# Two edges instead of four innermost in the one-hot tiles of an edge count that runs between convolution matmuls

## Chip, cores and metric

The kernel runs on one core of one Trainium2 chip. The metric is the device time of one execution in microseconds (us). Before the change it is 5633.63 us, the median of 3 runs (5628.16 to 5641.66). The profiler recorded one more execution, of 5639.85 us.

## What is computed

The reference is one layer of a network on x of shape (8, 256, 32, 32), in float32. Cut to what matters here:

```python
x = x + conv_attention(_ln_c(x))     # q, k, v = 3x3 convolutions 256 -> 256, GELU; 8 heads, 1024 tokens
t = _to_tokens(x)                    # 8192 tokens of 256
t = t + graph_moe(_ln_t(t), edge_index)   # edge_index: (2, 1048576) int32, node numbers 0..65535
# in graph_moe: every edge src -> dst adds to dst's softmax sums; then 4 experts, the best 2 of them used
```

The graph has 65,536 nodes, but only 8,192 tokens are there, and indices beyond the array fall on its last row. So an edge whose source is beyond the last token (and most are) reads the same row for its source: the kernel only has to know how many of them reach each destination. That is the **count**: a histogram of 1,048,576 edges over the 8,192 destinations.

## The kernel before

Five stages follow one another, with a barrier between them: `project_and_sort` (the three convolutions, and beside them the count), `attend`, `mix`, `route`, `experts`. The change touches the first alone.

**The convolutions.** For pass p = 0, 1, 2 (queries, keys, values) and image b = 0..7, PE makes eight *groups* g of 18 matmuls each (L401; stationary 128x128, moving 128x512, both split in a high and a low part, so three products for each of six slices). Each group leaves its sum in one of four PSUM tiles `ps_conv`. DVE (`combine`, L539 to L560) turns them into output lines: it does nothing for groups 0 and 1 (ACT copies those, L683), two operations each for groups 2 and 3 (L548, L549), one for groups 4 and 5 (L553), and one with two statistics operations for groups 6 and 7 (L555, L559). Pass 0 also normalises the input of the next image: mean and variance on PE (L340, L348), centring, a reciprocal of 6.5 us and a product on DVE (L474, L480, L483), squares and a square root on ACT, and forming the transformed input v on POOL (L291, L299), which the later passes load back from DRAM instead. Between images DVE aggregates the statistics (L593), reads the fields of the next edges (`parse`, L439 to L459, eleven operations), and after PE's two tiny matmuls (L356, L360) forms the scale and bias of the last image (`deviation` L487, `affine` L496).

**The count.** Edges are split into a high part (dst / 128, 64 bins, L454) and a low part (dst mod 128, 128 bins, L455). A *block* is 16 edges on each of the 128 partitions. For each block DVE makes two bf16 one-hot tiles (`one_hot`, L461 to L469, both at L466): `hot_hi` of 16 x 64 and `hot_lo` of 16 x 128 elements per partition, by comparing a ramp of bin numbers with the edges' fields. The ramp is a tile [128, 128, RUN], made once at L597, which holds each bin number RUN times. Then PE (`count`, L363 to L369) runs 8 matmuls: each takes two slices of edges, 2 x 64 columns of `hot_hi` as the stationary and 2 x 128 columns of `hot_lo` as the moving operand, and adds the product to the one PSUM tile `ps_count`. The tiles' layout is [partition, 16 / RUN, bins, RUN], so that the edges e of a run are innermost:

```python
for c in range(0, SUB // RUN, 2):          # L366
    for e in range(RUN):                   # L367
        pe.matmul(ps_count[:], hot_hi[k % HOTS][:, c:c + 2, :, e]..., hot_lo[k % HOTS][:, c:c + 2, :, e]..., ...)
shape = [P, SUB // RUN, bins, RUN]         # L465
dve.tensor_tensor(tile[at % HOTS][:], ramp[:, 0:bins, :]...,          # bins x RUN in a row, again for each q
                  of[:, cols].rearrange("p (q e) -> p q e", e=RUN).unsqueeze(2)..., ALU.is_equal)   # RUN edges, again for each bin
```

With RUN = 4 a matmul's neighbouring columns are 4 elements, 8 bytes, apart.

**The order** is written out by hand. Pass 0 has 2 blocks in each group, passes 1 and 2 have 3 (`PER_GROUP`), which is 16 and 24 blocks for an image and 512 in all. PE puts `count` behind the 4th, 10th and 16th convolution matmul of a group (L403), and waits there until the block's tiles are made (semaphore `hot`). DVE makes the blocks of group g + 1 before it combines group g (`period`, from L562), so the first blocks of an image stand behind the last combine of the image before and behind `parse`, and those of group 1 behind `deviation`. There are HOTS = 4 pairs of tiles: DVE waits for PE to have counted the block four before (semaphore `counted`). SP loads and stores the operands; none of its transfers reads the one-hots.

Of the kernel before, what the change touches and what calls it, by code (L numbers as in the profile page):

```python
# [62 lines left out]
def project_and_sort(nc, x, weights, gains, shifts, qk_high, qk_low, vals, v_rows, key_rows, edges, counts):  # L63
# [5 lines left out]
    ROWS, COLS2 = IH + 2, IW // 2  # L69
    VW = CT * ROWS * COLS2  # L70
    EDGE_COLS = edges.shape[1] // P
    SUB, RUN, HOTS = 16, 4, 4
    PER_GROUP = (2, 3, 3)
    WIDTH = [SUB * n * GROUPS for n in PER_GROUP]
    FIRST = [B * sum(WIDTH[:p]) for p in range(PASSES)]
# [1927 lines left out]
def build(nc, x4, x3, conv, gains, shifts, table, w_out, b_out, w_gat, att_src, att_dst, b_gat, gamma, beta,  # L2003
          w1, b1, w2, b2, edges, out):

    def dram(name, shape):
        return nc.dram_tensor(name, shape, F32, kind="Internal").ap()

    HE = w_gat.shape[1]
    H = att_src.shape[1]  # L2010
    qk_high, qk_low = (dram(n, (2, B, C, N)) for n in ("qk_high", "qk_low"))
    vals, x_mid, tokens = (dram(n, (B, C, N)) for n in ("vals", "x_mid", "tokens"))
    raw_hi, raw_lo = (dram(n, (B, C, N)) for n in ("raw_hi", "raw_lo"))
    v_rows = dram("v_rows", (B, 2, 4, P, CT * (IH + 2) * IW // 2))
    key_rows = dram("key_rows", (P, edges.shape[1] // P))
    raw_sums, shares = (dram(n, (B, HEADS, N)) for n in ("raw_sums", "shares"))
    node_rows = dram("node_rows", (M, H + HE))
    state_rows = dram("state_rows", (8, M + P, 3 * H + HE))
    gates = dram("gates", (w1.shape[0], M))
    with ExitStack() as ctx:  # L2020
        counts = ctx.enter_context(nc.sbuf_tensor("counts", [P, HI], F32))
        project_and_sort(nc, x4, conv, gains, shifts, qk_high, qk_low, vals, v_rows, key_rows, edges, counts)
        attend(nc, qk_high, qk_low, vals, table, raw_hi, raw_lo, raw_sums)
        keys = ctx.enter_context(nc.sbuf_tensor("keys", [P, edges.shape[1] // P], F32))
        features = ctx.enter_context(nc.sbuf_tensor("features", [P, HI, HE], F32))
        mix(nc, raw_hi, raw_lo, raw_sums, shares, key_rows, keys, x3, w_out, b_out, w_gat, x_mid, tokens, features)
        route(nc, features, counts, keys, att_src, att_dst, b_gat, gamma, beta, node_rows, state_rows, gates)
    experts(nc, tokens, x_mid, gates.rearrange("e (b n) -> e b n", b=B), w1, b1, w2, b2, out)
# [43 lines left out]
```

## Time and profile before

| what | value |
|---|---|
| median of 3 runs | 5633.63 us (5628.16 to 5641.66) |
| profiled execution: its own time, its span | 5639.85 us, 5638.1 us |
| busy of the span: PE, DVE, POOL, ACT | 4455.1, 3873.8, 2118.8, 1759.8 us |
| mean granted TensorE clock | 0.882 of 2.4 GHz |
| `project_and_sort` | 0 to 2165 us |
| `attend`, `mix`, `route`, `experts` end at about | 3545, 3860, 4870, 5638 us |

The stage that holds the change takes 2165 of 5638.1 us. The profile gives busy time for each engine; PE's matmuls (PE) and its weight loads (PEld) have rows of their own. A matmul's duration in a row reaches from its start to its modelled end and overlaps the next one's, so the pace of a stream is read from the distance of starts. A granted clock of 1.0 is 2.4 GHz, 0.5 is 1.2 GHz. DVE operations also overlap a little at their ends.

### The profile page before, as it was taken

The page shows a single profiled execution, that of the slowest core. Times are in us where ns is not written, and L with a number is a line of the kernel's source. Part 1 is how long each engine was busy: PE and PEld are TensorE (multiplying, and loading weights), DVE is VectorE, ACT ScalarE, POOL GpSimd, SP SyncE. Part 2 cuts the span into 40 slices and gives each one's busy share as a digit, 9 for nine tenths or more (in the row PEclk, how much of TensorE's full clock was granted, in tenths as well). Part 3 has the DMA queues.
Part 4 walks back from the last instruction along what each step waited for, and adds up shares of the span by engine and source line. Part 5 has one row for each costly group of instructions (what it writes and reads, how often), then busy time and mean ns, then how long its engine had stood idle before and what let it go on. Part 6 is the DMA issues. An engine that isn't in the chain of part 4 may idle for free. (4 is left out here: it accounts for less than half of the span.)

```text
span 5638.1 us, 60012 instructions
## 1 busy us (share of the span) xinstructions
PE 4455.1 (79%) x18694; PEld 3014.8 (53%) x18694; DVE 3873.8 (69%) x4924; ACT 1759.8 (31%) x2097; POOL 2118.8 (38%) x1441
## 2 busy tenths in 40 slices
PE   6888889898898987999999999563444441599999
PEld 3555555555555554555555555242444441377777
DVE  7778776666766666787777777456878886455555
ACT  1212211011100002888888888210000000244444
POOL 3233200000000003999989998321656663000000
PEclk8989999999999998999999999775666665799999
DMA  2222222222211212222222221652000002211121
GB/s 99 76 106 95 101 87 82 71 89 100 79 70 64 74 61 60 56 67 65 67 68 61 68 58 42 205 173 78 9 8 8 9 8 57 79 55 54 49 50 44
DMA packets 218615, 387.66 MB, mean 69 GB/s; under 512 B 92825, under 2 KB 113565, under 8 KB 217501
## 3 DMA queue, kind: packets, MB, share of 16 engines
q1 hardware_dynamic: 188960, 353.26, 20.4%
q0 software_dynamic: 16384, 6.65, 1.3%
q10 hardware_dynamic: 13056, 25.17, 1.2%
q8 instruction: 101, 1.65, 0.1%
q14 instruction: 114, 0.93, 0.1%
HBM read 249.53 MB, written 134.91 MB: 68 GB/s over the span
## 5 line engine op out<-in xcount | busy, mean ns | idle before, releaser
L368 PE MATMUL project_ps_count<-project_hot_lo,project_hot_hi 128*128 128x256 bf16 x4096 | 1030.0, 408 | 255.7 <-DVE project_hot_lo L466 255.7
L931 POOL TENSOR_TENSOR attend_prob_lo<-attend_prob,attend_prob_hi 128x1024 fp32r<-128x1024 f32 x448 | 1066.3, 2403 | 92.3 <-PE attend_ps_o L1062 77.7
L368 PEld LDWEIGHTS project_ps_count<-project_hot_lo,project_hot_hi 128*128 128x128 bf16 x4096 | 437.5, 119 | 743.2 <-DVE project_hot_lo L466 289.8
L1111 DVE CUSTOM_DVE_ANT_0 attend_spill<-attend_ring,attend_bias 128x1024 bf16<-128x1024 f32 x512 | 624.2, 1221 | 274.9 <-PE attend_ring L1000 213.9
L466 DVE TENSOR_TENSOR project_hot_lo<-project_ramp,project_lo 128x2048 bf16<-128x2048 bf16 x512 | 683.3, 1335 | 0.0
L401 PE MATMUL project_ps_conv<-project_v_lo,project_u_hi 128*128 128x512 f32 x1152 | 574.3, 499 | 0.0
L1124 DVE TENSOR_TENSOR attend_arg<-attend_ring,attend_bias 128x1024 f32<-128x1024 f32 x384 | 468.7, 1221 | 21.6 <-PE attend_ring L1034 18.7
L1182 ACT ACTIVATE attend_prob_hi<-attend_prob 128x1024 fp32r<-128x1024 f32 x448 | 475.3, 1061 | 15.2 <-PE attend_ps_o L1062 0.6
L401 PE MATMUL project_ps_conv<-project_v_hi,project_u_hi 128*128 128x512 f32 x1152 | 477.7, 415 | 0.1
L305 POOL TENSOR_TENSOR project_results<-project_results 128x2048 fp32r<-128x2048 f32 x16 | 83.3, 5207 | 1045.7 <-ACT project_results L651 1045.7
L1176 ACT ACTIVATE attend_prob<-attend_arg 128x1024 f32<-128x1024 f32 x384 | 405.9, 1058 | 224.0 <-DVE attend_arg L1124 203.0
L401 PE MATMUL project_ps_conv<-project_v_hi,project_u_lo 128*128 128x512 f32 x1152 | 471.8, 410 | 0.0
L466 DVE TENSOR_TENSOR project_hot_hi<-project_ramp,project_hi 128x1024 bf16<-128x1024 bf16 x512 | 409.0, 799 | 79.8 <-PE project_ps_count L368 79.8
L683 ACT ACTIVATE project_m<-project_ps_conv 128x512 f32<-128x512 f32 x48 | 28.7, 598 | 1374.6 <-PE project_ps_conv L401 1374.6
L1034 PE MATMUL attend_ring<-attend_q,attend_k 98*128 98x512 f32 x1024 | 358.4, 411 | 49.4 <-ACT attend_prob L1176 45.5
L1000 PE MATMUL attend_ring<-attend_k,attend_q 96*128 96x512 f32 x1024 | 354.9, 430 | 28.7 <-DMA attend_k<-qk_high 18.1
L1062 PE MATMUL attend_ps_o<-attend_prob_hi,attend_vt 128*65 128x512 f32 x896 | 361.8, 404 | 2.4 <-POOL attend_prob_lo L931 1.5
L1542 DVE TENSOR_TENSOR experts_gated<-experts_hid,experts_gate_all 128x512 f32<-128x512 f32 x256 | 199.8, 785 | 235.8 <-ACT experts_hid L1510 229.2
L1062 PE MATMUL attend_ps_o<-attend_prob_lo,attend_vt 128*65 128x512 f32 x896 | 353.7, 395 | 0.0
L1766 PE MATMUL route_ps_best<-route_differ,route_ident_b 128*128 128x512 bf16 x168 | 89.4, 532 | 323.3 <-DMA route_src_row<-node_rows,route_src_i 215.9
L1443 POOL CAST experts_tok_high<-experts_tok 128x1024 fp32r<-128x1024 f32 x16 | 19.5, 1222 | 761.3 <-DMA experts_gate_all<-gates 761.0
L401 PEld LDWEIGHTS project_ps_conv<-project_v_lo,project_u_hi 128*128 128x128 f32 x1152 | 237.5, 206 | 88.0 <-issue 1.7
(292 smaller groups left out, 8243.0 us busy)
## 6 DMA issues: line engine op xcount, KB each, us to landing
project_v_hi<-v_rows SPq DMA_DIRECT2D x64, 544.0 KB, 3.8
project_v_lo<-v_rows SPq DMA_DIRECT2D x64, 544.0 KB, 4.7
v_rows<-project_v_hi SPq DMA_DIRECT2D x32, 544.0 KB, 2.7
v_rows<-project_v_lo SPq DMA_DIRECT2D x32, 544.0 KB, 3.7
qk_high<-project_results SPq DMA_DIRECT2D x16, 1024.0 KB, 4.0
qk_low<-project_results SPq DMA_DIRECT2D x16, 1024.0 KB, 4.0
attend_q<-qk_high SPq DMA_DIRECT2D x128, 128.0 KB, 2.5
attend_k<-qk_high SPq DMA_DIRECT2D x128, 128.0 KB, 2.8
```

The costliest lines, as they stand in the source:

```text
L368: mm = pe.matmul(ps_count[:], hot_hi[k % HOTS][:, c:c + 2, :, e].rearrange("p q h -> p (q h)"), hot_lo[k % HOTS][:, c:c + 2, :, e].rearran ...
L401: mm = pe.matmul(ps_conv[g % 4][:], u[:, k, c, r, o * P:(o + 1) * P], v[:, k, at:at + HALF], start=n == 0, stop=n == 17)
L466: op = dve.tensor_tensor(tile[at % HOTS][:], ramp[:, 0:bins, :].unsqueeze(1).to_broadcast(shape), of[:, cols].rearrange("p (q e) -> p q e" ...
L931: pool.tensor_tensor(prob_lo[r][:], prob[r][:], prob_hi[r][:].bitcast(F32), ALU.subtract).then_inc(l_ready, 1)
L1000: mm = pe.matmul(buf[:, half, :], q4[j][0:KROWS, t * P:(t + 1) * P], k4[j][0:KROWS, half * HALF:(half + 1) * HALF], start=True, stop=True)
L1034: mm = pe.matmul(buf[:, half, :], k4[j][:, t * P:(t + 1) * P], q4[j][:, cols], start=True, stop=t not in ON_PE)
L1062: mm = pe.matmul(ps_o[half][:], left[:, t, :], right[:, half * HALF:(half + 1) * HALF], start=t == 0 and k == 0, stop=t == TILES - 1 and k ...
L1111: dve.tensor_tensor_reduce(spill[n % 2][:], buf[:].rearrange("p a b -> p (a b)"), bias[u // B % 2][:, t * P:t * P + N], -1.0, BIG, ALU.add ...
L1124: dve.tensor_tensor(arg[k % ARGS][:], buf[:].rearrange("p a b -> p (a b)"), bias[u // B % 2][:, t * P:t * P + N], ALU.add).then_inc(t_adde ...
L1176: act.activation(prob[r][:], src, ACT.Exp).then_inc(e_ready, 1)
L1182: act.activation(prob_hi[r][:], prob[r][:], ACT.Copy).then_inc(h_ready, 1)
L1542: dve.tensor_tensor(gated[:, t, :], hid[:, t, :], gate_all[i][:, e, :], ALU.mult).then_inc(h_gated, 1)
```

## The change

RUN becomes 2. The tiles keep their size (16 x 64 and 16 x 128 bf16 elements), but their layout becomes [partition, 8, bins, 2]: two edges innermost, and eight runs instead of four. A matmul's neighbouring columns are then 2 elements, 4 bytes, apart. The loops at L366 and L367 go over 4 x 2 instead of 2 x 4, again 8 matmuls of 128 x 256 columns for each block. The ramp holds each bin number twice instead of four times, and DVE's edge operand repeats 2 values for each bin before it goes on instead of 4.

```diff
-    SUB, RUN, HOTS = 16, 4, 4
+    SUB, RUN, HOTS = 16, 2, 4
```

## Rows read from the trace of the kernel before

**Rows 1.** Busy time by stretch: us, PE, PEld, DVE, ACT, POOL (x instructions), clock, DMA.
```profile
0.00:2165.00 2165.00, 1880.21 (x7773) 1172.84 (x7773) 1481.95 (x1828) 273.55 (x257) 264.34 (x87) 0.93 0.22 82
```
**Rows 2.** DVE at L593, once per image: min/median/max ns, first and last start.
```profile
L593 DVE BATCH_NORM_AGGREGATE project_mv<-project_stats x24: 255/264/265, 140.1 to 2165.0; 128x2 f32<-128x24 f32 x24
```
**Rows 3.** Waits, 665 to 2165 us: who waited for whom, us in total, times, longest.
```profile
PE project_ps_count L368 <- DVE project_hot_lo L466: 155.8, 35, 8.8
...
DVE project_results L555 <- PE project_ps_conv L401: 160.1, 34, 7.6
...
DVE project_hot_hi L466 <- PE project_ps_count L368: 79.8, 83, 1.4
```
**Rows 4.** PE in time order, pass 1, full clock: start us, duration us, instruction.
```profile
1247.03 2.01 PE L368 MATMUL project_ps_count<-project_hot_lo,project_hot_hi 128*128 128x256 bf16 x8
...
1249.12 0.39 PE L401 MATMUL project_ps_conv<-project_v_hi,project_u_lo 128*128 128x512 f32 x1
1249.35 0.40 PE L401 MATMUL project_ps_conv<-project_v_hi,project_u_hi 128*128 128x512 f32 x1
...
1250.29 2.02 PE L368 MATMUL project_ps_count<-project_hot_lo,project_hot_hi 128*128 128x256 bf16 x8
```
**Rows 5.** PE in time order, start of an image, [idle before <-releaser].
```profile
1275.99 0.40 PE L401 MATMUL project_ps_conv<-project_v_hi,project_u_hi 128*128 128x512 f32 x1
1283.82 2.02 PE L368 MATMUL project_ps_count<-project_hot_lo,project_hot_hi 128*128 128x256 bf16 x8 [7.43 <-DVE project_hot_lo L466]
...
1287.34 0.63 PE L401 MATMUL project_ps_conv<-project_v_hi,project_u_lo 128*128 128x512 f32 x1
1287.77 0.63 PE L401 MATMUL project_ps_conv<-project_v_hi,project_u_hi 128*128 128x512 f32 x1
1288.20 2.04 PE L368 MATMUL project_ps_count<-project_hot_lo,project_hot_hi 128*128 128x256 bf16 x8
...
1296.38 2.02 PE L368 MATMUL project_ps_count<-project_hot_lo,project_hot_hi 128*128 128x256 bf16 x8 [1.28 <-DVE project_hot_lo L466]
```
**Rows 6.** Instructions of L368: min/median/max ns, first and last start.
```profile
L368 PEld LDWEIGHTS project_ps_count<-project_hot_lo,project_hot_hi x4096: 110/117/151, 62.3 to 2161.6; 128*128 128x128 bf16 x196
L368 PE MATMUL project_ps_count<-project_hot_lo,project_hot_hi x4096: 395/409/437, 62.3 to 2161.8; 128*128 128x256 bf16 x196
```
**Rows 7.** PE in time order, stage `route`, contiguous bf16 operand, full clock.
```profile
4310.92 0.38 PE L1766 MATMUL route_ps_best<-route_differ,route_ident_b 128*128 128x512 bf16 x1
...
4311.14 1.05 PE L1769 MATMUL route_ps_best<-route_ident,route_src_row 128*128 128x128 f32 x8
...
4312.02 0.38 PE L1766 MATMUL route_ps_best<-route_differ,route_ident_b 128*128 128x512 bf16 x1
```
**Rows 8.** DVE at L466, both tiles: min/median/max ns, first and last start.
```profile
L466 DVE TENSOR_TENSOR project_hot_hi<-project_ramp,project_hi x512: 674/683/4004, 60.4 to 2149.3; 128x1024 bf16<-128x1024 bf16 x171
L466 DVE TENSOR_TENSOR project_hot_lo<-project_ramp,project_lo x512: 1209/1217/5651, 61.0 to 2150.0; 128x2048 bf16<-128x2048 bf16 x171
```
**Rows 9.** DVE in time order, end of one image and start of the next.
```profile
1275.51 0.69 DVE L555 TENSOR_TENSOR project_results<-project_m,project_ps_conv 128x512 f32<-128x512 f32 x1 [7.65 <-PE project_ps_conv L401]
...
1281.94 0.69 DVE L466 TENSOR_TENSOR project_hot_hi<-project_ramp,project_hi 128x1024 bf16<-128x1024 bf16 x1
1282.54 1.22 DVE L466 TENSOR_TENSOR project_hot_lo<-project_ramp,project_lo 128x2048 bf16<-128x2048 bf16 x1
1283.68 0.68 DVE L466 TENSOR_TENSOR project_hot_hi<-project_ramp,project_hi 128x1024 bf16<-128x1024 bf16 x1
```
**Rows 10.** DVE in time order, an image of pass 0 (no idle between the first two).
```profile
443.14 0.69 DVE L466 TENSOR_TENSOR project_hot_hi<-project_ramp,project_hi 128x1024 bf16<-128x1024 bf16 x1
...
481.99 1.29 DVE L559 BATCH_NORM_STATS2 project_stats<-project_results 128x6 f32<-128x512 f32 x2
489.05 0.69 DVE L555 TENSOR_TENSOR project_results<-project_m,project_ps_conv 128x512 f32<-128x512 f32 x1 [5.77 <-PE project_ps_conv L401]
```
**Rows 11.** DVE groups of `route`, by shape: xcount | busy us, mean ns | idle before.
```profile
L1901 DVE TENSOR_TENSOR route_same<-route_ps_same,route_tgt_f 128x1024 f32<-128x1024 f32 x21 | 25.7, 1225 | 45.8 <-PE route_ps_same L1758 45.8
...
L1904 DVE TENSOR_TENSOR route_scratch<-route_same,route_before 128x1024 f32<-128x1024 f32 x21 | 25.6, 1219 | 0.0
...
L1947 DVE TENSOR_TENSOR route_zt<-route_tables,route_state 128x2048 f32<-128x2048 f32 x1 | 2.3, 2292 | 0.0
...
L1836 DVE TENSOR_TENSOR route_wts<-route_wts,counts 128x256 f32<-128x256 f32 x1 | 0.4, 426 | 0.7 <-ACT route_wts L1786 0.7
...
L1826 DVE TENSOR_TENSOR route_state<-route_cand,route_node 128x256 f32<-128x256 f32 x1 | 0.4, 424 | 0.0
```

## The prediction

> **What bounds the kernel now.** I read the stretches first: the stage with the count is 2165 us long, PE is busy for 1880 of it, DVE for 1482 [rows 1]. DVE's statistics operation comes once per image; 23 steps between its first and last start give (2165.0 - 140.1) / 23 = 88.0 us for an image, in every pass alike [rows 2]. Then the waits of passes 1 and 2: PE waits for DVE's one-hots 35 times, 155.8 us in all; DVE waits for PE's convolutions for 160.1 us and for free tiles for 79.8 us [rows 3]. So DVE mostly has room, and PE sets the pace but for some waits at fixed places. PE in order of time shows them. From one block's count to the next pass 3.26 us [rows 4]: the count's matmuls start (2.01 - 0.41) / 7 = 0.229 us apart (the last one's duration taken off), eight are 1.83 us, and six convolution matmuls at 0.23 us are 1.4 us. Two stalls stand at an image's start: 7.43 us before its first count and 1.28 us before its fourth [rows 5]. Check of passes 1 and 2: 24 x 3.26 = 78.2, stalls 8.7, slow convolution matmuls behind the stall about 1.2, together 88.1 us.
>
> **What a column costs.** A convolution matmul moves 512 columns, 4 bytes apart, in 0.23 us, 0.45 ns each [rows 4]. A count matmul moves 256 columns, 8 bytes apart, in 0.229 us: 0.89 ns each. The column is not slow because of the clock: behind the 7.43 us stall the clock stands at its lower level, 1.2 GHz, the convolution matmuls go from 0.23 to 0.43 us (1287.34 to 1287.77), and the group of eight counts takes 2.02 us as ever [rows 5]. At 1.2 GHz a column takes 1/1.2 = 0.83 ns; so at 2.4 GHz the count's matmuls run as if the clock were halved. What else is special in them? Not their weights: their load takes 117 ns [rows 6], and in `route` eight pairs of load and 128-column matmul pass in 4312.02 - 4311.14 = 0.88 us, 0.11 us a pair. Not bf16: a contiguous bf16 matmul of 512 columns hands over after 0.22 us, 0.43 ns each [rows 7]. What is left is the distance of columns.
>
> **Rule against row.** The Trainium skill ("SBUF — State Buffer", SBUF: two separate sides) says that SBUF is read in lines of 16 bytes and that two hits on a line are enough for full bandwidth. Bf16 elements 8 bytes apart have two hits, so by this rule they stream at full rate already, and the change would bring nothing. That is rival C below; the trace speaks against it with 0.89 ns at either level of the clock.
>
> **The change, part by part.**
> 1. *Count matmuls*, 8 x 512, same shapes. The moving columns come 4 bytes apart, as the convolution's do. Bounds for their pace: 0.11 us, the nearest row with a load and a matmul in turn, and 0.229, no change. The convolution's 0.45 ns a column gives 0.115; I take 0.12, since it is nearest in kind and the load of 117 ns just fits beside it. A block then saves 8 x 0.109 = 0.87 us, and comes every 2.39 us.
> 2. *Weight loads*: same number and columns, also closer together; beside the matmuls, nothing.
> 3. *DVE's two operations* a block, 683 and 1217 ns [rows 8], starting 0.60 and 1.14 us apart [rows 9]: 1.74 us a block. Elements, types and the order of writing stay; the edge operand now repeats one 4-byte word instead of two. Bounds: 1.74, and 3.35 us if pairs were lost (below). I take 1.74.
> 4. *Ramp*: 128 x 128 x 2 instead of x 4, once before the first image, at most a fraction of a us; nothing. No DMA, POOL or ACT instruction changes, and no wait is added.
>
> **Passes 1 and 2 (16 images).** Does DVE keep up? Per group PE would need 3 x 2.39 = 7.2 us. DVE needs 3 x 1.74 = 5.2 and at most 2.1 for the combine (0.7 and two statistics of 0.69), 7.3 in the two statistics groups, but there the groups ahead or behind have less (no blocks are made in group 7). Waits for free tiles: the third block of a group must wait for PE's last count of the group before, 0.5 us ahead of the group's end; it is done 1.6 us into the next group, which needs it at 5.7. So PE stays the bound inside an image. The stall of 7.43 us does not move: it is DVE's chain from the last convolution (1275.51) over statistics and parsing to the first one-hot at 1283.7 [rows 9], and PE waits for it however fast it counts. So does the 1.28 us. At the lower clock behind the stall the first count gains nothing and the second, where the clock rises, about half [rows 5]. So 22.5 blocks x 0.87 = 19.6 us per image, 313 us in all. The cover that made DVE free is thin then: DVE is busy for some 57 of 68 us.
>
> **Pass 0 (8 images).** There DVE has more to do and waits for POOL, which shows in operations stretched to 4 to 5.65 us [rows 8]. It works without a gap from 443.14 (blocks 6 and on) until 481.99 + 1.3 = 483.3 us, and only then waits 5.77 us for PE's last group [rows 10]. In that stretch faster counts only lengthen PE's waits. What is left is four blocks ahead of the chain (counts 0 at the low clock, 1, 2, 3: about 2.6 us) and the last group, which starts when block 14 is made and ends some 2.5 us sooner. 5 us an image, 40 us in all.
>
> **Sum.** 313 + 40 = 353 us. The profiled execution's own time is 5639.85 us (span 5638.1 and 1.75 around it), 6.2 above the median; it would come to 5287. Against the median of 5633.6: **5281 us**.
>
> Its own range. Pace 0.11: 8 x 0.119 = 0.95 a block, 22.5 x 0.95 x 16 = 343. Pace 0.16, where a load of 117 ns and a gap of 0.04 could not be hidden: 8 x 0.07 = 0.55, 199 us. Pass 0 between 1 and 9 us an image, 8 to 72. So 207 to 415 saved: 5219 to 5427.
>
> **Rivals.**
> - *A, DVE becomes the bound.* A word that is read alone, not with its neighbour, costs extra time on DVE's port. Price of a block h between 1.74 and 3.35, middle 2.55 us. An image of passes 1 and 2 is then 24h, 13.3 us of parsing, combining and statistics and about 4 of waits at the borders: 24h + 17; pass 0 loses about 12 x (h - 1.74) of its 5 us. Gain = 16 x (71 - 24h) + 8 x (5 - 12(h - 1.74)): 1343 - 480h, none from **h = 2.80 us** on. At 2.55: 119 us, 5515 us. For it: the pattern is new. Against it: L1901 holds one word for 128 elements in 1225 ns where a plain one takes 1219, and L1836 holds each word for 4 elements in 426 against 424 [rows 11].
>   The Trainium skill ("Vector Engine (DVE) Microarchitecture Reference", 5.2) gives full rate only for runs of two or more adjacent 4-byte words, 1.054 ns a column, and 1.73 with one source hopping on every element; it does not list a word read again. By that price h would be about 2.8 and the time about 5630 us, an estimate.
> - *B, slower.* DVE's operation at L466 no longer takes two elements a step, as rows of two are too short for it. A one-per-step operation of 1024 elements takes 1219 ns, one of 2048 takes 2292 [rows 11]; less the overlap of 0.08 they are 1.14 and 2.21, h = 3.35. This is beyond the point of 2.80: 1343 - 1608 = -265, **5899 us**. Against it: the inner row still has two neighbours.
> - *C, nothing.* The distance is not what slows the count: 5634 us.
> - *D, half.* The weight load sets the pace, 0.16 us: 199 + 40 = 239 saved, 5395 us.
>
> **How the numbers follow.** Forecast 0.80, D 0.06, A 0.06, B 0.04, C 0.04. Faster by over 0.2% (about what a measurement tells from no change here): forecast, D and most of A, 0.90. Same: C and a part of A, 0.05. Slower: B and a part of A, 0.05. Forecast and D hold 0.86; the range of 5220 to 5430 takes both with the ends of the unknown costs, some 8 in 10.
>
> **What would show it.** Count groups of eight from 2.01 to about 1.2 us, block to block 2.4 us; L466 still 683 and 1217 ns; images of passes 1 and 2 at 68 to 69 us, of pass 0 at 83; the first stall still 7.4 us. At the lower clock the count as slow as before. It is wrong if the group of eight stays above 1.7 us (C), if L466 grows (A, B), or if PE waits for one-hots in the middle of an image of passes 1 and 2.

## The result

With two edges innermost the kernel takes 5245.33 us, the median of 4 runs (5241.56 to 5249.11), against 5637.65 for the kernel before in 4 runs (5628.16 to 5644.14): a ratio of 0.9312, 95% interval 0.9294 to 0.9329, 392 us less. The forecast was 5281 us in a range of 5220 to 5430. The profiled execution has a span of 5239.8 us.

The instructions are the same in kind, number and order on every engine, but for the ramp, whose copy covers 256 elements instead of 512.

The first view answers to [rows 4, 5]: PE in order of time in pass 1, the end of one image and the start of the next. The columns are start us, duration us, instruction and, in brackets, the idle time before it.

```profile
1092.58 1.08 PE L368 MATMUL project_ps_count<-project_hot_lo,project_hot_hi 128*128 128x256 bf16 x8
...
1094.90 1.09 PE L368 MATMUL project_ps_count<-project_hot_lo,project_hot_hi 128*128 128x256 bf16 x8
...
1096.52 0.39 PE L401 MATMUL project_ps_conv<-project_v_lo,project_u_hi 128*128 128x512 f32 x1
1096.74 0.40 PE L401 MATMUL project_ps_conv<-project_v_hi,project_u_lo 128*128 128x512 f32 x1
...
1097.21 1.08 PE L368 MATMUL project_ps_count<-project_hot_lo,project_hot_hi 128*128 128x256 bf16 x8
...
1107.11 1.89 PE L368 MATMUL project_ps_count<-project_hot_lo,project_hot_hi 128*128 128x256 bf16 x8 [7.43 <-DVE project_hot_lo L466]
...
1109.22 0.63 PE L401 MATMUL project_ps_conv<-project_v_hi,project_u_lo 128*128 128x512 f32 x1
1109.65 0.58 PE L401 MATMUL project_ps_conv<-project_v_hi,project_u_hi 128*128 128x512 f32 x1
1110.07 0.40 PE L401 MATMUL project_ps_conv<-project_v_lo,project_u_hi 128*128 128x512 f32 x1
...
1110.77 1.08 PE L368 MATMUL project_ps_count<-project_hot_lo,project_hot_hi 128*128 128x256 bf16 x8
```

A group of eight lasts 1.08 us instead of 2.01. With 0.274 for the last one, the matmuls start (1.08 - 0.274) / 7 = 0.115 us apart instead of 0.229. From count to count pass 2.31 us (1094.90 to 1097.21) instead of 3.26. The stall at the image's start is 7.43 us as before, to the hundredth. Behind it stands the one place where the change brings next to nothing: at the lower clock the first group takes 1.89 us instead of 2.02, and the convolution matmuls are 0.43 us apart (1109.22 to 1109.65). From 1110.07 on the clock of this image is up again.

One wait is new. In the image at 1200 us DVE forms the weights of the next pass, from 1199.97 to 1208.5, before it makes one-hots again, and PE, which now comes sooner, stands still for 4.92 us in the middle of the image. It happens once in passes 1 and 2; the kernel before has no such wait (32 waits of PE for one-hots in 16 images, against 33).

```profile
1199.97 4.98 DVE L521 TENSOR_TENSOR project_front<-project_front 128x1536 f32<-128x1536 f32 x1
...
1210.33 1.89 PE L368 MATMUL project_ps_count<-project_hot_lo,project_hot_hi 128*128 128x256 bf16 x8 [4.92 <-DVE project_hot_lo L466]
```

The next view gives the instructions of L368 and L466 with min/median/max in ns, first and last start. It answers to [rows 6, 8].

```profile
L368 PEld LDWEIGHTS project_ps_count<-project_hot_lo,project_hot_hi x4096: 96/97/149, 61.4 to 1777.0; 128*128 128x128 bf16 x196
L368 PE MATMUL project_ps_count<-project_hot_lo,project_hot_hi x4096: 273/274/437, 61.4 to 1777.1; 128*128 128x256 bf16 x196
```
```profile
L466 DVE TENSOR_TENSOR project_hot_hi<-project_ramp,project_hi x512: 670/686/3915, 59.5 to 1768.2; 128x1024 bf16<-128x1024 bf16 x171
L466 DVE TENSOR_TENSOR project_hot_lo<-project_ramp,project_lo x512: 1206/1221/3542, 60.1 to 1768.8; 128x2048 bf16<-128x2048 bf16 x171
```

DVE makes the one-hots as fast as before: 686 and 1221 ns against 683 and 1217. The weight load fell from 117 to 97 ns.

Last comes the pace of the images, read from the start of DVE's aggregation, which comes once in each image (as [rows 2]). For each kernel there are two lines: five images inside pass 0, and 17 from the end of the last image of pass 0 to the end of pass 2. The kernel before:

```profile
L593 DVE BATCH_NORM_AGGREGATE project_mv<-project_stats x5: 263/263/264, 228.1 to 577.9; 128x2 f32<-128x24 f32 x5
L593 DVE BATCH_NORM_AGGREGATE project_mv<-project_stats x17: 255/264/265, 746.0 to 2165.0; 128x2 f32<-128x24 f32 x17
```

And the changed one:

```profile
L593 DVE BATCH_NORM_AGGREGATE project_mv<-project_stats x5: 262/264/265, 211.7 to 546.1; 128x2 f32<-128x24 f32 x5
L593 DVE BATCH_NORM_AGGREGATE project_mv<-project_stats x17: 256/263/265, 698.2 to 1780.1; 128x2 f32<-128x24 f32 x17
```

An image of pass 0 went from (577.9 - 228.1) / 4 = 87.5 to 83.6 us, one of passes 1 and 2 from (2165.0 - 746.0) / 16 = 88.7 to 67.6 us. In the two profiles the stage ends 385 us earlier (2165.0 and 1780.1): pass 0 is 746.0 - 698.2 = 48 us shorter, passes 1 and 2 the other 337. The other stages take 3473.1 and 3459.7 us; over the nine profiles of experiments that follow, this remainder lies between 3452 and 3479 us, so these 13 us are scatter.

### The profile page after: what moved, and what is told of

Same layout as the page of the kernel before. It is cut to its first block and busy times, and to the rows that moved or that the text cites. A ratio compares the mean times of both kernels' runs of the same rounds, so it can differ in the third digit from the quotient of the medians.

```text
span 5239.8 us, 60012 instructions
## 1 busy us (share of the span) xinstructions
PE 4007.1 (76%) x18694; PEld 2890.4 (55%) x18694; DVE 3870.1 (74%) x4924; ACT 1759.2 (34%) x2097; POOL 2127.6 (41%) x1441
## 5 line engine op out<-in xcount | busy, mean ns | idle before, releaser
L1111 DVE CUSTOM_DVE_ANT_0 attend_spill<-attend_ring,attend_bias 128x1024 bf16<-128x1024 f32 x512 | 624.3, 1221 | 275.5 <-PE attend_ring L1000 214.6
L368 PE MATMUL project_ps_count<-project_hot_lo,project_hot_hi 128*128 128x256 bf16 x4096 | 595.1, 289 | 302.6 <-DVE project_hot_lo L466 302.6
L466 DVE TENSOR_TENSOR project_hot_lo<-project_ramp,project_lo 128x2048 bf16<-128x2048 bf16 x512 | 683.2, 1334 | 0.0
L368 PEld LDWEIGHTS project_ps_count<-project_hot_lo,project_hot_hi 128*128 128x128 bf16 x4096 | 372.5, 101 | 529.2 <-DVE project_hot_lo L466 349.3
L401 PE MATMUL project_ps_conv<-project_v_lo,project_u_hi 128*128 128x512 f32 x1152 | 520.1, 451 | 0.0
L1124 DVE TENSOR_TENSOR attend_arg<-attend_ring,attend_bias 128x1024 f32<-128x1024 f32 x384 | 468.7, 1221 | 21.7 <-PE attend_ring L1034 18.9
L466 DVE TENSOR_TENSOR project_hot_hi<-project_ramp,project_hi 128x1024 bf16<-128x1024 bf16 x512 | 424.0, 828 | 0.0
L1542 DVE TENSOR_TENSOR experts_gated<-experts_hid,experts_gate_all 128x512 f32<-128x512 f32 x256 | 183.8, 722 | 227.4 <-ACT experts_hid L1510 220.1
```

The lines of the kernel that those rows point to most:

```text
L368: mm = pe.matmul(ps_count[:], hot_hi[k % HOTS][:, c:c + 2, :, e].rearrange("p q h -> p (q h)"), hot_lo[k % HOTS][:, c:c + 2, :, e].rearran ...
L401: mm = pe.matmul(ps_conv[g % 4][:], u[:, k, c, r, o * P:(o + 1) * P], v[:, k, at:at + HALF], start=n == 0, stop=n == 17)
L466: op = dve.tensor_tensor(tile[at % HOTS][:], ramp[:, 0:bins, :].unsqueeze(1).to_broadcast(shape), of[:, cols].rearrange("p (q e) -> p q e" ...
L1111: dve.tensor_tensor_reduce(spill[n % 2][:], buf[:].rearrange("p a b -> p (a b)"), bias[u // B % 2][:, t * P:t * P + N], -1.0, BIG, ALU.add ...
L1124: dve.tensor_tensor(arg[k % ARGS][:], buf[:].rearrange("p a b -> p (a b)"), bias[u // B % 2][:, t * P:t * P + N], ALU.add).then_inc(t_adde ...
```

## Which operand's distance it is

The forecast put the gain on the moving operand's columns. Both operands changed their distance, so two kernels change one each. The first gives `hot_lo` alone (moving) two edges innermost, the second `hot_hi` alone (stationary). Each tile gets a ramp of its own; the slices are chosen so that the same edges meet.

```diff
-    SUB, RUN, HOTS = 16, 2, 4
+    SUB, RUN_HI, RUN_LO, HOTS = 16, 4, 2, 4
...
-                        for e in range(RUN):
-                            mm = pe.matmul(ps_count[:], hot_hi[k % HOTS][:, c:c + 2, :, e]...,
-                                           hot_lo[k % HOTS][:, c:c + 2, :, e]...,
+                    def pair(tile, r, edge):
+                        q, step = edge // r, 4 // r
+                        return tile[:, q:q + step + 1:step, :, edge % r]
+                    for c in range(0, SUB, 8):
+                        for e in range(4):
+                            mm = pe.matmul(ps_count[:], pair(hot_hi[k % HOTS], RUN_HI, c + e),
+                                           pair(hot_lo[k % HOTS], RUN_LO, c + e),
```

> Only hot_lo (the moving operand of the count) has two edges innermost, its columns 4 bytes apart; hot_hi (the stationary operand) keeps four, 8 bytes apart. Theory of the moving distance: the count's matmuls start 0.115 us apart as with the whole change, the group of eight lasts 1.08 us, the weight load stays at 117 ns as before, and the time is within 10 us of the changed kernel's 5245 us. Rival, the stationary operand's distance sets the pace: group of 2.01 us, 5638 us. A load of 117 ns that just fails to fit beside the matmul would give a pace between 0.12 and 0.16 us and 5255 to 5400 us.

Measured: 5254.29 us (5245.41 to 5265.2), ratio to the kernel before 0.9325 (0.9298 to 0.9351). The whole change had 0.9312.

The second:

```diff
-    SUB, RUN, HOTS = 16, 2, 4
+    SUB, RUN_HI, RUN_LO, HOTS = 16, 2, 4, 4
...
+                    for c in range(0, SUB // RUN_HI, 2):
+                        for e in range(RUN_HI):
+                            mm = pe.matmul(ps_count[:],
+                                           hot_hi[k % HOTS][:, c:c + 2, :, e].rearrange("p q h -> p (q h)"),
+                                           hot_lo[k % HOTS][:, c // 2, :, e:e + 3:2].rearrange("p l e -> p e l"),
```

> The other half alone: hot_hi has two edges innermost, hot_lo keeps four, so the moving columns stay 8 bytes apart (the edges of a pair are taken from one run, so its two halves of 128 columns start 4 bytes apart). Theory of the moving distance: nothing gained, group of 2.01 us, 5638 us within 10; the weight load falls from 117 to 97 ns and nobody notices. Rival, the stationary operand's distance sets the pace: group near 1.08 us and 5245 us.

Measured: 5632.87 us (5623.13 to 5642.98), ratio 1.0004 (0.9988 to 1.002).

PE in order of time, the kernel with only the moving operand closer:

```profile
1098.58 1.12 PE L373 MATMUL project_ps_count<-project_hot_lo,project_hot_hi 128*128 128x256 bf16 x8
...
1100.93 1.12 PE L373 MATMUL project_ps_count<-project_hot_lo,project_hot_hi 128*128 128x256 bf16 x8
```

And the one with only the stationary operand closer, at the lower clock (convolution matmuls 0.43 us apart):

```profile
1116.39 0.63 PE L403 MATMUL project_ps_conv<-project_v_hi,project_u_lo 128*128 128x512 f32 x1
1116.81 0.63 PE L403 MATMUL project_ps_conv<-project_v_hi,project_u_hi 128*128 128x512 f32 x1
1117.24 2.04 PE L369 MATMUL project_ps_count<-project_hot_lo,project_hot_hi 128*128 128x256 bf16 x8
1118.92 0.59 PE L403 MATMUL project_ps_conv<-project_v_lo,project_u_hi 128*128 128x512 f32 x1
```

The moving operand carries nearly all of the gain; the stationary one alone brings nothing. One expectation failed: the weight load was to fall to 97 ns with the stationary operand closer, but its median stayed at 117 ns there, and at 114 ns with only the moving one closer. It is 97 ns only where both are. So its duration does not follow from the stationary operand's distance alone; what else sets it is not shown.

One fine point: with only the moving one closer the group lasts 1.12 us, (1.12 - 0.277) / 7 = 0.120 us a matmul instead of 0.115. The load of 114 ns may be just long enough to show. Over 4096 matmuls that would be 20 us. In the profile an image of passes 1 and 2 takes 68.5 us instead of 67.6, which is 15 us over 16 images; but the medians of the kernels are 9 us apart and the ranges of their runs overlap, so that part isn't settled.

## How the distance is paid

Two more values of the same constant, 8 and 1, put the columns 16 and 2 bytes apart.

```diff
-    SUB, RUN, HOTS = 16, 2, 4
+    SUB, RUN, HOTS = 16, 8, 4
```

> Eight edges innermost in both tiles, columns 16 bytes apart, one in each 16 bytes. If the cost of a column grows in proportion to its distance (0.45 ns at 4 bytes, 0.89 at 8), it is 1.8 ns: a pace of 0.46 us, a group of about 3.8 us, an image of passes 1 and 2 of 88.5 + 24 x 8 x 0.228 = 132 us, and the kernel near 5638 + 16 x 44 + 8 x 22 = 6520 us. Rival, one price for every distance beyond 4 bytes: pace 0.229 us and 5638 us. By the Trainium skill (SBUF - State Buffer, two separate sides) the step from two hits on a 16-byte line to one is the only one that costs, and this would be the first slow case.

Measured: 6939.16 us (6930.11 to 6941.82), ratio 1.231 (1.2282 to 1.2339).

```diff
-    SUB, RUN, HOTS = 16, 2, 4
+    SUB, RUN, HOTS = 16, 1, 4
```

> One edge innermost: the columns lie side by side, 2 bytes apart, and DVE's edge operand holds one element for all bins. PE: pace 0.115 us as at 4 bytes, since a column costs a clock; a pace under 0.11 would say that 4 bytes still cost something. DVE: if rows of one element lose the pairing, hot_hi takes 1.22 and hot_lo 2.29 us, a block costs h = 3.35 us of DVE, DVE becomes the bound, and by the prediction's formula the kernel takes about 5638 + 265 = 5903 us. If pairing holds, h = 1.74 and 5245 us.

Measured: 5861.38 us (5850.08 to 5870.62), ratio 1.0408 (1.0383 to 1.0433).

The kernel with 16 bytes took 419 us more than foretold; the last section returns to that. PE in order of time there:

```profile
1106.43 0.39 PE L401 MATMUL project_ps_conv<-project_v_hi,project_u_lo 128*128 128x512 f32 x1
1106.66 0.40 PE L401 MATMUL project_ps_conv<-project_v_hi,project_u_hi 128*128 128x512 f32 x1
1106.90 3.85 PE L368 MATMUL project_ps_count<-project_hot_lo,project_hot_hi 128*128 128x256 bf16 x8
...
1110.97 0.63 PE L401 MATMUL project_ps_conv<-project_v_hi,project_u_lo 128*128 128x512 f32 x1
1111.40 0.63 PE L401 MATMUL project_ps_conv<-project_v_hi,project_u_hi 128*128 128x512 f32 x1
1111.83 0.63 PE L401 MATMUL project_ps_conv<-project_v_lo,project_u_hi 128*128 128x512 f32 x1
1112.25 0.63 PE L401 MATMUL project_ps_conv<-project_v_hi,project_u_lo 128*128 128x512 f32 x1
1112.68 0.59 PE L401 MATMUL project_ps_conv<-project_v_hi,project_u_hi 128*128 128x512 f32 x1
1113.11 3.86 PE L368 MATMUL project_ps_count<-project_hot_lo,project_hot_hi 128*128 128x256 bf16 x8
```

And with 2 bytes, PE and then DVE's two operations:

```profile
1100.79 1.05 PE L368 MATMUL project_ps_count<-project_hot_lo,project_hot_hi 128*128 128x256 bf16 x8 [1.49 <-DVE project_hot_lo L466]
...
1104.13 1.05 PE L368 MATMUL project_ps_count<-project_hot_lo,project_hot_hi 128*128 128x256 bf16 x8 [0.89 <-DVE project_hot_lo L466]
```
```profile
L466 DVE TENSOR_TENSOR project_hot_hi<-project_ramp,project_hi x512: 1205/1216/5566, 59.0 to 2389.2; 128x1024 bf16<-128x1024 bf16 x171
L466 DVE TENSOR_TENSOR project_hot_lo<-project_ramp,project_lo x512: 2274/2281/4629, 60.1 to 2390.3; 128x2048 bf16<-128x2048 bf16 x171
```

The pace of a matmul of 256 columns, with the last one's duration taken off each group:

| bytes between columns | us a matmul | ns a column | kernel, us |
|---|---|---|---|
| 2 | (1.05 - 0.273) / 7 = 0.111 | 0.43 | 5861 |
| 4 | 0.115 | 0.45 | 5245 |
| 8 | 0.229 | 0.89 | 5638 |
| 16 | (3.86 - 0.638) / 7 = 0.460 | 1.80 | 6939 |

From 4 bytes on the cost is in proportion to the distance: 0.45, 0.89, 1.80. The pace at 16 bytes was foretold at 0.46 us. This price does not depend on the clock: with 16 bytes the group takes 3.85 us behind convolution matmuls at the full clock (1106.90) and 3.86 at the lower one (1113.11), with 8 bytes 2.01 and 2.04. With 4 bytes it does: 1.08 us at the full clock and 1.89 at the lower one, (1.89 - 0.437) / 7 = 0.208 us a matmul or about 0.81 ns a column, which is one clock at 1.2 GHz (0.83 ns). So from 4 bytes down the array's pace of one column a clock is the bound (0.42 ns at 2.4 GHz), and at 2 bytes next to nothing is left to win. The Trainium skill ("SBUF — State Buffer", SBUF: two separate sides) has two hits on a 16-byte line as enough for full bandwidth. For this operand the runs say otherwise: 8 bytes, two hits, costs twice what 4 bytes does, and the step to 16 bytes, one hit, doubles it again. The trace of the kernel before had told that already, and the measurement decides.

At 2 bytes PE has its best pace and the kernel is slower than before the change, since DVE's operation at L466 no longer handles two elements a step: it takes 1216 and 2281 ns, close to the 1219 and 2292 of rival B, and PE now waits 1.49 and 0.89 us before a count. Rival B's formula gave +265 us for that; measured are 5861.38 - 5628.82 = +233 us (the kernel before had 5628.82 beside these four runs). So of the four values two edges innermost is the only one at which both engines are at their best rate, and that explains why going from 4 to 2 helps and on to 1 hurts.

## Who bounds an image now

If PE bounded every image, less counting would shorten every image. This kernel leaves half of the count's matmuls out, so half of the edges aren't counted; the one-hots are all made.

```diff
-                    for c in range(0, SUB // RUN, 2):
+                    for c in range(0, SUB // RUN // 2, 2):
```

> The changed kernel with 4 of the 8 count matmuls of each block left out (half the edges aren't counted); DVE makes all one-hots as before. It asks who bounds an image now. If PE's work does throughout, each block saves 4 x 0.115 = 0.46 us: 11 us for an image of passes 1 and 2, 7.4 for one of pass 0, 5245 - 235 = 5010 us. My theory: pass 0 is held by DVE and its waits for POOL (2 us an image or less), and in passes 1 and 2 DVE, busy for 57 of 67 us, takes over below about 60: 6 to 7 us an image; together 100 to 130 us, 5115 to 5145 us, and PE waits for one-hots in the middle of the images.

Measured: 5110.44 us (5104.55 to 5117.81), ratio to the kernel before 0.9064 (0.9038 to 0.9091), 135 us less than the changed kernel.

```profile
L593 DVE BATCH_NORM_AGGREGATE project_mv<-project_stats x4: 262/264/264, 203.6 to 442.4; 128x2 f32<-128x24 f32 x4
L593 DVE BATCH_NORM_AGGREGATE project_mv<-project_stats x17: 255/264/264, 664.2 to 1637.0; 128x2 f32<-128x24 f32 x17
```

An image of passes 1 and 2 takes (1637.0 - 664.2) / 16 = 60.8 us, 6.8 less of the 11 that PE was spared: DVE takes over there at about 60 us, as foretold, and PE's weight loads wait for one-hots 222 times where they waited 71 times in the changed kernel. An image of pass 0 takes (442.4 - 203.6) / 3 = 79.6 us, 4.0 less of 7.4; I had written 2 or less, and so the time is just under the 5115 to 5145 us expected. So pass 0 isn't held by DVE as firmly as I thought, and what holds it had to be asked directly. The next pair cuts POOL's operations of the stage to a sliver, in the changed kernel and in the one before. The transformed input v is then mostly zero and the low parts are left out; all waits stay.

```diff
-                    rows = front[:, XN:RS].rearrange("p (h w) -> p h w", w=PADW)
+                    rows = front[:, XN:XN + 4 * PADW].rearrange("p (h w) -> p h w", w=PADW)
...
-                    pool.tensor_tensor(v_f[idx % 2].rearrange(...
+                    pool.tensor_tensor(v_f[idx % 2][:, 0:4 * COLS2].rearrange(...
-                    pool.tensor_tensor(v_lo[:, k, :], v_f[idx % 2], v_hi[:, k, :].bitcast(F32), ALU.subtract
+                    pool.tensor_tensor(v_lo[:, k, 0:64], v_f[idx % 2][:, 0:64], v_hi[:, k, 0:64].bitcast(F32), ...
-                    pool.tensor_tensor(y[i].bitcast(F32R), y[i], high.bitcast(F32), ALU.subtract)
+                    pool.tensor_tensor(y[i][:, 0, 0:64].bitcast(F32R), y[i][:, 0, 0:64], high[:, 0, 0:64]...
```

> The changed kernel with POOL's operations of the first stage (forming v, its low part, the low part of y) cut to a sliver, so most of v is zero; all waits stay. Theory: pass 0 gained only 4.2 us an image from the closer columns because DVE's one-hots there are stretched behind POOL's operations (1334 ns on average against a median of 1221, 828 against 686: 17 us an image in pass 0). Without that DVE is done earlier and PE becomes the bound of most of an image: pass 0 comes from 83.5 to 70 to 75 us. Passes 1 and 2 stay at 67. Together 70 to 100 us less, 5145 to 5175 us. Rival: the normalisation's own chain (variance, root, reciprocal) holds pass 0, POOL only fills gaps: pass 0 at 80 us or more.

Measured: 5141.9 us (5136.8 to 5152.75), ratio 0.9128 (0.9101 to 0.9155).

> The same in the kernel before, with columns 8 bytes apart. Theory: with POOL out of the way PE bounds pass 0 in both kernels, so the closer columns are worth more there than 4.2 us: 9 to 12 us an image, and this kernel's images of pass 0 stand at 82 to 86 us; total 5638 less 15 to 45. Rival: the difference between the two kernels in pass 0 stays near 4 us an image.

Measured: 5572.95 us (5568.03 to 5576.34), ratio 0.9889 (0.9864 to 0.9915).

Pass 0 with thin POOL operations; first with columns 4 bytes apart, then with 8, and last DVE's larger one-hot in the first of them:

```profile
L595 DVE BATCH_NORM_AGGREGATE project_mv<-project_stats x5: 262/264/265, 179.4 to 455.7; 128x2 f32<-128x24 f32 x5
```
```profile
L595 DVE BATCH_NORM_AGGREGATE project_mv<-project_stats x5: 262/265/265, 205.3 to 533.5; 128x2 f32<-128x24 f32 x5
```
```profile
L468 DVE TENSOR_TENSOR project_hot_lo<-project_ramp,project_lo x512: 1209/1217/1351, 49.7 to 1655.0; 128x2048 bf16<-128x2048 bf16 x171
```

| image of pass 0, us | POOL as it is | POOL thin |
|---|---|---|
| columns 8 bytes apart | 87.5 | 82.1 |
| columns 4 bytes apart | 83.6 | 69.1 |
| the closer columns bring | 3.9 | 13.0 |

No large one-hot is stretched any more (1351 ns at most, where single ones took up to 5651 [rows 8]). DVE is busy for 3729.4 us instead of 3873.8 in the kernel before and for 3725.5 instead of 3870.1 in the changed one, 18 us less for each of the 8 images of pass 0. The closer columns are worth 13.0 us an image instead of 3.9, against 16 x 0.95 = 15 us of spared matmul time. So 9 of the 13 us were lost to POOL's operations. That they act through DVE's stretched one-hots, and not by a longer chain of the normalisation, is read from the waits: in pass 0 neither PE nor DVE waits for POOL, and DVE's wait for ACT in that chain is as long with thin POOL operations as without. Four images of pass 0, the kernel before and then the same with thin operations:

```profile
DVE project_front L480 <- ACT project_front L626: 29.2, 4, 7.8
```
```profile
DVE project_front L482 <- ACT project_front L628: 29.7, 4, 8.0
```

Nor does the nearly empty v change PE's pace: an image of passes 1 and 2 takes 67.4 us in the changed kernel with thin operations (67.6 without) and 88.9 us in the one before (88.7). The changed kernel is just below the 5145 to 5175 us expected. The kernel before became 58 us faster by the thin operations, where 15 to 45 was expected; its stage ends 53 us sooner, of which seven images at 5.4 make 38, and the rest comes before the first image's end, which I had not counted.

## The stall that stayed, and a faster version

Both kernels stand still for 7.4 us at each image of passes 1 and 2. If that is DVE's chain of statistics, parsing and first one-hots, then DVE can do the parsing and the first one-hots of the next image before the last combine, where it waits for PE anyway (3.75 us in the changed kernel).

```diff
-                    parse(p, q)
-                    for n in range(per):
-                        one_hot(p, b, n)
                     if first and p:
                         lower_weights(p, NP - 1)
...
+                        if g == GROUPS - 1 and not (last and p == PASSES - 1):
+                            np_, nb = (p + 1, 0) if last else (p, b + 1)
+                            parse(np_, q + 1)
+                            for n in range(PER_GROUP[np_]):
+                                one_hot(np_, nb, n)
                         combine(p, q, g, i)
...
+                parse(0, 0)
+                for n in range(PER_GROUP[0]):
+                    one_hot(0, 0, n)
                 passes(dve, period)
```

> The changed kernel, with the parsing of the next image's edges and its first group of one-hots moved ahead of the last combine, into DVE's wait for PE's last group. Theory that the 7.4 us stall at an image's start is DVE's chain of statistics, parsing and first one-hot: the stall goes, and with it the low clock behind it (together about 8 us); DVE, busy for 57 us an image, then sets a floor near 60 us, so passes 1 and 2 come from 67 to about 60 us an image and pass 0 from 83.5 to about 80: 5245 - 16 x 7 - 8 x 3.5 = 5105 us. Rival, the stall is something else (operand loads, statistics alone): 5245 us.

Measured: 5066.44 us (5056.47 to 5074.74), ratio to the kernel before 0.8992 (0.8964 to 0.9021). It is the fastest kernel of this study and computes all of the reference.

> The same move in the kernel before (four edges innermost). PE is the bound inside the images by a wide margin there, DVE is busy for 57 of 88 us, so the stall of 7.4 us and the slow convolution matmuls behind it go in full: 8.5 us an image in passes 1 and 2, about 4 in pass 0: 5638 - 136 - 32 = 5470 us. The closer columns are then worth 365 us on top of this order, a little less than the 392 us they brought on the old one, since DVE comes to its limit.

Measured: 5460.74 us (5454.0 to 5467.7), ratio 0.9684 (0.9657 to 0.9712).

PE at an image's start in the faster version, then its images, then its busy time over passes 1 and 2 (length, PE, PEld, DVE, ACT, POOL, granted clock, share of DMA, GB/s):

```profile
1005.97 1.08 PE L368 MATMUL project_ps_count<-project_hot_lo,project_hot_hi 128*128 128x256 bf16 x8 [1.23 <-DVE project_hot_lo L466]
...
1008.29 1.09 PE L368 MATMUL project_ps_count<-project_hot_lo,project_hot_hi 128*128 128x256 bf16 x8
```
```profile
L595 DVE BATCH_NORM_AGGREGATE project_mv<-project_stats x5: 263/264/264, 208.7 to 518.2; 128x2 f32<-128x24 f32 x5
L595 DVE BATCH_NORM_AGGREGATE project_mv<-project_stats x17: 257/264/264, 656.2 to 1598.0; 128x2 f32<-128x24 f32 x17
```
```profile
640.00:1600.00 960.00, 915.20 (x5485) 687.17 (x5483) 921.65 (x1285) 130.67 (x130) 48.26 (x11) 0.99 0.31 111
```

The stall is 1.23 us instead of 7.43, in all 16 images at most 2.3, the clock behind it is full (group of 1.08 us), and the granted clock of passes 1 and 2 is 0.99. An image there takes (1598.0 - 656.2) / 16 = 58.9 us instead of 67.6, one of pass 0 77.4 instead of 83.6. The kernel is 39 us faster than the 5105 us expected. DVE is busy for 921.65 of 960 us, 96%, and PE for 95%, so both have hardly any idle time left. In the kernel before, the same move brings 5638 to 5461 us, near the 5470 foretold. One expectation was wrong: I thought the closer columns would be worth less on the new order, 365 us, since DVE comes to its limit. They are worth 5461 - 5066 = 394 us, as much as the 392 on the old one.

## Why the prediction was right, point by point

- **The distance of the columns is what makes the count slow.** This is shown by the rows of the changed kernel, by the two kernels with one operand closer, and by the costs from 2 to 16 bytes. Rival C, that nothing changes, falls.
- **Pace of 0.12 us between bounds of 0.11 and 0.229.** The term was sized by the convolution's 0.45 ns a column (0.115) and rounded up for the weight load. Measured: 0.115. A block comes 0.95 us sooner (3.26 to 2.31) where 0.87 was taken. Rival D, the load as the bound, falls: it is hidden, and with both operands closer its duration went down as well, which step 2 had put at nothing and which is worth at most the 0.005 us a matmul above.
- **The low clock behind the stall.** The first group gains little, as said (2.02 to 1.89). The second group, where the clock rises, takes between 1.08 and 1.88 us in the 16 images, 1.37 on average, instead of 2.04: it gains 0.67 of 0.95 us. I had given it half.
- **Passes 1 and 2: 19.6 us an image.** Measured 21.1 (88.7 to 67.6). The term that was too small is the block: 22.5 x 0.95 = 21.4, less the one new wait of 4.9 us, spread over 16 images, is 21.1. Over 16 images this is 337 us where 313 was forecast, the largest part of the 39 us by which 392 exceeds 353.
- **The stall stays.** 7.43 us in both, 1.28 and 1.27 at the fourth count. Its cause, DVE's chain, is shown by the version in which most of it goes.
- **DVE keeps up.** Its operations cost what they did: 1221 ns where one 4-byte word is repeated against 1217 where two are. PE waits at one other place than the two known ones, once, for 4.92 us. The prediction had named a wait in the middle of an image as a sign against it; the cause here is DVE's work on the next pass's weights, which the prediction had not counted, and not dearer one-hots. Rivals A and B fall for this change. (A's second price was rounded coarsely: 1.74 x 1.73 / 1.054 is 2.86, and 5664 us by the formula, not about 5630.) B's price came true with one edge innermost, with 233 us for the formula's 265.
- **Pass 0: 5 us an image, 40 in all.** Measured 3.9 in the middle of the pass and 48 us in all: 11.5 before the first image's end (140.1 to 128.6), some 25 in the six images after it, and 11.4 in the last, which has no next image to normalise. So the images in the middle gained less than the 5 us assumed, and the two at the ends twice as much; that the total still came near is partly luck. The cause given, DVE behind POOL, is borne out by the thin operations: 13.0 us without POOL's work.
- **The sum.** 353 forecast. In the profiles the stage gained 385 (24 more in passes 1 and 2, 8 more in pass 0); by the medians it is 392, and the last 7 us are within the scatter of the other stages. The result lies 25 us inside the fast end of the range, which was worked out with a pace of 0.11 us, close to the 0.115 measured.

## What to carry to other kernels

Read the pace of a matmul stream as ns a column, at both levels of the clock: a group that takes as long at 1.2 GHz as at 2.4 GHz isn't bound by the array, and the distance of the moving operand's columns is the first thing to look at. Lay out what the array streams so that neighbouring columns are at most 4 bytes apart, and check at the same time what the layout does to the engine that writes it: here one edge innermost would have been best for PE and cost DVE its pairing. And when a bound moves, look for what is left standing in fixed places: moving DVE's parsing and first one-hots into a wait brought another 179 us.

## What was not expected

**With columns 16 bytes apart the clock falls while PE works.** The kernel took 6939 us where the pace alone gave 6520. PE stood busy, and yet the convolution matmuls between the counts are 0.43 us apart for long stretches, as in the rows above: 0.23 us apart until 1106.66, then a group of 3.85 us, and slow from 1110.97 on, with no idle time before any of them. In passes 1 and 2 of this profile 37 groups can be read that have convolution matmuls at the full clock ahead and others behind; behind all 37 the clock is at its lower level. The granted clock of the stage:

```profile
0.00:3470.00 3470.00, 3260.65 (x7778) 1585.88 (x7778) 1449.35 (x1834) 274.43 (x259) 255.64 (x87) 0.73 0.14 51
```

It is 0.73, against 0.93 in the kernel before [rows 1], though PE is busy for 3260 of 3470 us. An image of passes 1 and 2 takes (3466.9 - 1027.4) / 16 = 152.5 us there instead of the 132 of the pace alone. The convolution matmuls at 0.43 instead of 0.23 us make up some 20 us of it. The runs show slow columns and the lower clock together; why the clock falls is not shown.

**How long the clock stays low behind the stall differs from image to image.** In the image shown above it is back after three slow convolution matmuls, in the one of [rows 5] after six. That is no effect of the change: the clock is still low through the whole first block in 11 of the 16 images of passes 1 and 2 here and in 13 of 16 in the kernel before. Another image of the changed kernel:

```profile
837.94 1.89 PE L368 MATMUL project_ps_count<-project_hot_lo,project_hot_hi 128*128 128x256 bf16 x8 [7.57 <-DVE project_hot_lo L466]
...
841.76 0.63 PE L401 MATMUL project_ps_conv<-project_v_hi,project_u_hi 128*128 128x512 f32 x1
842.20 1.84 PE L368 MATMUL project_ps_count<-project_hot_lo,project_hot_hi 128*128 128x256 bf16 x8
```

The second group takes 1.84 us here and 1.08 in the image above. Before the change this was hidden, since a group takes about as long at either clock (2.01 to 2.05 us). What decides when the clock rises is not shown.
